# A gated graph network on one core: the state turned by VectorE blocks and a round trip through DRAM

## The chip, the core and the metric

The kernel runs on one core of a Trainium2 chip. The metric is the device time of one execution in microseconds. A core has TensorE (PE in the profile; its weight loads are PEld), VectorE (DVE), ScalarE (ACT), GpSimd (POOL) and SyncE (SP). Each works off its own queue in order, and they meet at semaphores. The DMA engines are shared by all issuers.

## What is computed

`x` is 32 x 256 x 256 (batch, nodes, features), `adj` 256 x 256, the weights `w3`, `w4`, `w5` are 256 x 512, `u3` and `u5` 256 x 256, all in float32:

```python
h = jnp.maximum(_layernorm(x, axis=-1), 0.0)
for _ in range(3):
    a_in = jnp.einsum('nm,bmd->bnd', adj, h)
    a_out = jnp.einsum('nm,bmd->bnd', adj, h)
    av = jnp.concatenate([a_in, a_out], axis=-1)
    z = sigmoid(_lin(av, w3_w, w3_b) + _lin(h, u3_w, u3_b))
    r = sigmoid(_lin(av, w4_w, w4_b) + _lin(h, u3_w, u3_b))
    hv = tanh(_lin(av, w5_w, w5_b) + _lin(r * h, u5_w, u5_b))
    h = (1.0 - z) * h + z * hv
out = x + h
```

Both adjacency inputs are the same matrix, so the kernel adds the two halves of each `w` once (`fold`) and multiplies with 256 x 256 matrices.

## The kernel before

**Tiling.** A group is two batch entries, 512 columns (`COLS`). There are 16 groups, worked on as two streams `s` of 8 rounds with 3 steps each: 48 slots `q`, and slot `j` of a round's six belongs to stream `j % 2`. Features lie on partitions in two chunks of 128 (index `c`, `k` or `o`); the states are `h_t` and, for the first step, `h0_t`, 128 x 1024 per stream. The loop body holds six slots, `j` = 2 to 7, and runs 7 times; slots 0 and 1 stand before it and the last four behind it.

**Precision.** Every operand is split into a rounded part and a remainder (`_hi`, `_lo`; ACT copies the first, DVE subtracts for the second), and each product takes three matmuls per chunk: `hi*hi`, `lo*hi`, `hi*lo` (`product`, L571 to L585). One product of a matrix with a state is 12 matmuls of 512 columns over two PSUM banks.

**A slot on PE before** (`slot`, from L649): the product with `u3` of the state (`z_ps`, kept by ACT as `shared`, since z and r both need it); `aggregate` (adj times the state, 24 matmuls of 256 columns, into `agg_ps`); `close_cand` for the slot before (`u5` times `rh`, added into `cand_ps`); `w3` into `z_ps`; `w4` into `r_ps`; `turn_state`; `w5` into `cand_ps`.

**Two layouts.** `aggregate` needs the state with nodes on partitions (`nat_hi`, `nat_lo`), the other products need features there. The update yields features on partitions, so `turn_state` (L625) turns the new `h_t` with eight 128 x 128 transposes on PE into `agg_ps`, from where ACT (L382) and DVE (L503) write `nat_hi` and `nat_lo` for the next slot. The normalised input `h0_rows` lies the other way round; `turn_first` (L636) turns it with eight more PE transposes for each group, and ACT copies the result into `h0_t` (L323).

**The update.** DVE forms `r_pre` (L489), ACT the sigmoid `r_gate` (L372), DVE `rh` (L508), ACT `rh_hi` (L387), DVE `rh_lo` (L515); these feed `close_cand` one slot later. ACT takes tanh of `cand_ps` (L335), DVE multiplies by `z_gate` (L452) and adds `kept_h` (L457): the new state. `state_hi` and `state_lo` (L326, L440) follow for the next product with `u3`. In the last step of a group (`last_step`) DVE adds the residual instead (`add_residual`, L471). SP copies `x_in` to `x_kept_rows` for it, refills `x_in` and stores `out_rows`.

**Order.** All orders are written out by hand in the five `slot` functions; nothing is scheduled by a tool. In two slots of a round DVE also takes the statistics of a coming group (`layernorm_stats`, `j` = 2, 3), and in two ACT normalises it (`normalise`, L309, `j` = 3, 4).

Of the kernel before, what the change touches and what calls it, by code (L numbers as in the profile page):

```python
# [5 lines left out]
F32 = mybir.dt.float32  # L6
# [13 lines left out]
def gated_graph_network(nc, x, adj, w3_w, w3_b, u3_w, u3_b, w4_w, w4_b, w5_w, w5_b, u5_w, u5_b, out):  # L20

# [18 lines left out]
    assert KC == 2 and NC == 2 and COLS == 512 and GROUPS % STREAMS == 0 and STREAMS == 2  # L43


    x_groups = x.rearrange("(g b) (c p) d -> g p b c d", b=GB, p=P)
    out_groups = out.rearrange("(g b) (c p) d -> g p b c d", b=GB, p=P)

    with ExitStack() as ctx:
# [17 lines left out]
        bias_rows = sb("bias_rows", [P, P])  # L67
        bias_cols = sb("bias_cols", [P, 10])
# [19 lines left out]

        nat_hi = per_stream("nat_hi", [P, RC, D], F32R)
        nat_lo = per_stream("nat_lo", [P, RC, D], F32R)  # L90
        h0_t = per_stream("h0_t", [P, KC, COLS])
# [4 lines left out]
        shared = per_stream("shared", [P, KC, COLS])  # L96
        z_gate = per_stream("z_gate", [P, KC, COLS])
        not_z = sb("not_z", [P, KC, COLS])
        kept_h = per_stream("kept_h", [P, KC, COLS])
        agg_hi = sb("agg_hi", [P, KC, COLS], F32R)  # L100
        agg_lo = sb("agg_lo", [P, KC, COLS], F32R)
        r_pre = sb("r_pre", [P, KC, COLS])
        r_gate = sb("r_gate", [P, KC, COLS])
        rh = sb("rh", [P, KC, COLS])
# [3 lines left out]
        z_cand = sb("z_cand", [P, KC, COLS])  # L108

# [9 lines left out]

# [3 lines left out]
        out_rows_free = [sem(f"out_rows_free{s}") for s in range(STREAMS)]  # L123
# [7 lines left out]
        bias_turned = sem("bias_turned")  # L131
        bias_copied = sem("bias_copied")
# [9 lines left out]
        x_kept = [sem(f"x_kept{s}") for s in range(STREAMS)]  # L142
        out_done = sem("out_done")

# [17 lines left out]
        not_z_done = sem("not_z_done")  # L162
        kept_done = sem("kept_done")
        z_cand_done = sem("z_cand_done")
        h_done = sem("h_done")
        state_hi_done = sem("state_hi_done")
# [4 lines left out]
        def count(q, c):  # L171

            return 2 * q + (c + 1)

        def whole(q):

            return q + 1

        def run_slots(eng, slot):

            slot(0, 0, -1, True, True)
            slot(1, 1, 0, False, True)
            with nc.Fori(0, ROUNDS - 1, engines=(eng.engine,), hint_back_edge=True) as i:
                for j in range(STREAMS, TPR + STREAMS):
                    slot(TPR * i + j, j, i, False, True)
# [6 lines left out]

            return j % STREAMS, (j // STREAMS) % STEPS


        def prep_bank(n, c):
            return (z_ps, r_ps, cand_ps, r_ps, cand_ps, agg_ps)[n][c][:, 0:256]  # L200

        block = ctx.enter_context(nc.Block())


        @block.sync
        def _(sp):
# [4 lines left out]
            def load_mat(m):  # L211
                sp.dma_start(rows[m][:], sources[m].rearrange("(c p) k -> p c k", p=P)).then_inc(mat_loaded[m], 16)

            for s in range(STREAMS):
                sp.sem_inc(out_rows_free[s], 16)
            load_x(0, 0)
            load_mat("u3")
            sp.wait_ge(blank_set, 2)
            for n, b in enumerate((w3_b, u3_b, w4_b, w5_b, u5_b)):
                sp.dma_start(bias_rows[KC * n:KC * (n + 1), :], b.rearrange("(c p) -> c p", p=P)  # L220
                             ).then_inc(bias_loaded, 16)
            load_mat("w4")
# [4 lines left out]
            def keep_x(s, i):  # L227

                sp.wait_ge(x_loaded[s], 16 * i + 16)
                sp.dma_start(x_kept_rows[s][:], x_in[s][:]).then_inc(x_kept[s], 16)  # L230

            def refill(g, s, i):

                sp.wait_ge(mean_var_done, g - 1)
                sp.wait_ge(h0_done, g - 1)
                sp.wait_ge(x_kept[s], 16 * i)
                load_x(g, s)

            def store(g, s):
                sp.wait_ge(out_done, 2 * g + 2)  # L240
                sp.dma_start(out_groups[g], out_rows[s][:].rearrange("p (b c) d -> p b c d", b=GB)
                             ).then_inc(out_rows_free[s], 16)
# [489 lines left out]
```

## Time and profile before

| | us |
|---|---|
| median of 3 runs (888.95 to 890.05) | 889.32 |
| span of the profiled execution, first to last instruction | 885.5 |
| PE busy in it, 4569 matmuls | 868.6 |
| PE weight loads | 733.2 |
| DVE busy | 598.5 |
| ACT busy | 569.5 |
| POOL busy | 27.4 |

The profile is one execution. Its span is 3.8 us under the median of the runs, which also hold what lies before the first and behind the last instruction. Times in it are counted from the span's start. Matmuls are pipelined: one shows as about 0.40 us for 512 columns, though the next starts 0.23 us later, so a stretch of PE is read by the distance of two starts. A line of groups gives the busy time, the mean of one instruction in ns, and the idle time just ahead of it with what ended it.

### The profile page before, as it was taken

To read this page: it belongs to the slowest core of one execution; us is meant where nothing else is said; L and a number is where in the kernel's file an instruction comes from. 1 tells how busy PE (TensorE), PEld (TensorE's weight loads), DVE (VectorE), ACT (ScalarE), POOL (GpSimd) and SP (SyncE) were. 2 spreads that over 40 slices of the span, in tenths; PEclk is the share of its full clock that TensorE was granted. 3 is DMA by queue.
4 is the path that set the end of the run, shared out by engine and by line. 5 is a ranking of instruction groups with operands and counts; after the bars stand their busy time and mean duration, and the time that the engine had idled before them with its cause. 6 is when DMAs were issued, how large, how long until landed. Compare 5 with 4: busy or idle time off the path is not lost.

```text
span 885.5 us, 12317 instructions
## 1 busy us (share of the span) xinstructions
PE 868.6 (98%) x4569; PEld 733.2 (83%) x4569; DVE 598.5 (68%) x902; ACT 569.5 (64%) x926; POOL 27.4 (3%) x73
## 2 busy tenths in 40 slices
PE   5999999999999999999999999999999999999997
PEld 4888888888888888888888888888888888888885
DVE  5567666676577666767676776767766677666666
ACT  6666666666665676556765577656675667666653
POOL 2000000010000100000000000000000000000000
PEclk9999999999999999999999999999999999999999
DMA  6000022000220002200021000300012000110001
GB/s 225 25 1 1 1 72 71 0 0 0 71 71 0 0 0 71 71 0 0 0 85 57 0 0 4 114 24 0 0 47 95 0 0 0 47 47 1 1 1 48
DMA packets 20881, 27.71 MB, mean 31 GB/s; under 512 B 890, under 2 KB 18052, under 8 KB 20868
## 3 DMA queue, kind: packets, MB, share of 16 engines
q1 hardware_dynamic: 20324, 26.75, 8.6%
q10 hardware_dynamic: 544, 0.79, 0.3%
q8 instruction: 9, 0.15, 0.1%
q14 instruction: 4, 0.03, 0.0%
HBM read 10.75 MB, written 8.39 MB: 22 GB/s over the span
## 4 chain that ended last, share of the span: by engine, by line
PE 97%; DVE 1%; DMA 1%; ACT 0%; issue 0%; DVEq 0%; SPq 0%
PE z_ps L576 10%; PE z_ps L582 10%; PE z_ps L578 10%; PE cand_ps L578 10%; PE cand_ps L576 10%; PE cand_ps L582 10%; PE agg_ps L612 5%; PE r_ps L576 5%; PE agg_ps L616 5%; PE r_ps L578 5%; PE agg_ps L613 5%; PE r_ps L582 5%; PE agg_ps L632 5%; PE agg_ps L642 1%; DMA rows_u<-in_L_gnn_u_w_dram 1%
## 5 line engine op out<-in xcount | busy, mean ns | idle before, releaser
L480 DVE TENSOR_TENSOR agg_lo<-agg_ps,agg_hi 128x512 fp32r<-128x512 f32 x96 | 66.4, 692 | 92.9 <-ACT agg_hi L347 92.9
L335 ACT ACTIVATE cand<-cand_ps,gate_bias 128x512 f32<-128x512 f32 x96 | 66.2, 690 | 73.7 <-PE cand_ps L582 73.7
L347 ACT ACTIVATE agg_hi<-agg_ps 128x512 fp32r<-128x512 f32 x96 | 57.7, 601 | 71.7 <-PE agg_ps L616 71.7
L489 DVE TENSOR_TENSOR r_pre<-r_ps,shared 128x512 f32<-128x512 f32 x96 | 66.0, 687 | 48.9 <-PE r_ps L582 46.8
L612 PE MATMUL agg_ps<-adj_hi,nat_hi 128*128 128x256 f32 x384 | 98.6, 279 | 0.0
L613 PE MATMUL agg_ps<-adj_lo,nat_hi 128*128 128x256 f32 x384 | 98.4, 279 | 0.0
L440 DVE TENSOR_TENSOR state_lo<-h_t,state_hi 128x1024 fp32r<-128x1024 f32 x48 | 58.8, 1226 | 53.9 <-ACT state_hi L326 53.9
L452 DVE TENSOR_TENSOR z_cand<-z_gate,cand 128x512 f32<-128x512 f32 x96 | 66.2, 690 | 37.2 <-ACT cand L335 37.2
L354 ACT ACTIVATE z_gate<-z_ps,gate_bias 128x512 f32<-128x512 f32 x96 | 66.2, 689 | 38.7 <-PE z_ps L582 37.5
L372 ACT ACTIVATE r_gate<-r_pre,gate_bias 128x512 f32<-128x512 f32 x96 | 69.3, 722 | 28.7 <-DVE r_pre L489 28.7
L387 ACT ACTIVATE rh_hi<-rh 128x512 fp32r<-128x512 f32 x96 | 59.2, 632 | 42.9 <-DVE rh L508 42.9
L344 ACT ACTIVATE shared<-z_ps 128x512 f32<-128x512 f32 x96 | 55.4, 593 | 44.9 <-PE z_ps L582 44.9
L576 PE MATMUL cand_ps<-agg_hi,w_hi 128*128 128x512 f32 x192 | 79.7, 415 | 0.0
L576 PE MATMUL r_ps<-agg_hi,w_hi 128*128 128x512 f32 x192 | 77.1, 401 | 0.0
L576 PE MATMUL z_ps<-agg_hi,w_hi 128*128 128x512 f32 x192 | 75.9, 396 | 0.2 <-ACT agg_hi L347 0.2
L576 PE MATMUL z_ps<-state_hi,u_hi 128*128 128x512 f32 x192 | 76.1, 396 | 0.0
L578 PE MATMUL z_ps<-agg_hi,w_lo 128*128 128x512 f32 x192 | 76.0, 396 | 0.0
L578 PE MATMUL r_ps<-agg_hi,w_lo 128*128 128x512 f32 x192 | 76.0, 396 | 0.0
L578 PE MATMUL cand_ps<-rh_hi,u_lo 128*128 128x512 f32 x192 | 75.9, 395 | 0.0
L578 PE MATMUL cand_ps<-agg_hi,w_lo 128*128 128x512 f32 x192 | 75.9, 395 | 0.0
L616 PE MATMUL agg_ps<-adj_hi,nat_lo 128*128 128x256 f32 x384 | 75.9, 279 | 0.0
L578 PE MATMUL z_ps<-state_hi,u_lo 128*128 128x512 f32 x192 | 75.8, 395 | 0.0
(89 smaller groups left out, 1876.6 us busy)
## 6 DMA issues: line engine op xcount, KB each, us to landing
x_in<-in_x_dram SPq DMA_DIRECT2D x16, 512.0 KB, 3.5
x_kept_rows<-x_in SPq DMA_DIRECT2D x16, 512.0 KB, 3.8
out_dram<-out_rows SPq DMA_DIRECT2D x15, 512.0 KB, 2.9
rows_w<-in_L_gnn_w_w_dram SPq DMA_DIRECT2D x2, 512.0 KB, 6.6
rows_w<-in_L_gnn_w_w_dram ACTq DMA_DIRECT2D x1, 512.0 KB, 6.3
rows_u<-in_L_gnn_u_w_dram SPq DMA_DIRECT2D x2, 256.0 KB, 6.9
out_dram<-out_rows SPq DMA_DIRECT2D x2, 256.0 KB, 2.2
rows_adj<-in_adj_dram ACTq DMA_DIRECT2D x1, 256.0 KB, 3.9
```

Source lines behind the costliest of these rows:

```text
L335: nc.scalar.activation(cand[:, c], cand_ps[c][:], ACT.Tanh, bias=gate_bias[:, 2, c:c + 1]).then_inc(cand_done, 1)
L354: nc.scalar.activation(z_gate[s][:, c], z_ps[c][:], ACT.Sigmoid, bias=gate_bias[:, 0, c:c + 1])
L372: nc.scalar.activation(r_gate[:, c], r_pre[:, c], ACT.Sigmoid, bias=gate_bias[:, 1, c:c + 1]).then_inc(r_done, 1)
L452: nc.vector.tensor_tensor(z_cand[:, c], z_gate[s][:, c], cand[:, c], ALU.mult).then_inc(z_cand_done, 1)
L480: nc.vector.tensor_tensor(agg_lo[:, c], agg_ps[c][:], agg_hi[:, c].bitcast(F32), ALU.subtract).then_inc(agg_lo_done, 1)
L489: nc.vector.tensor_tensor(r_pre[:, c], r_ps[c][:], shared[s][:, c], ALU.add).then_inc(r_pre_done, 1)
L576: pe.matmul(bank[:], hi[m][:, k, rows_o], part_hi[:, k], start=opens and k == 0, stop=False, skip_group_check=True)
L578: pe.matmul(bank[:], lo[m][:, k, rows_o], part_hi[:, k], start=False, stop=False, skip_group_check=True)
L582: mm = pe.matmul(bank[:], hi[m][:, k, rows_o], part_lo[:, k], start=False, stop=k == KC - 1, skip_group_check=True)
L612: pe.matmul(dst, nat_hi[s][:, rc, cols_d], hi["adj"][:, c], start=c == 0, stop=False)
L613: pe.matmul(dst, nat_hi[s][:, rc, cols_d], lo["adj"][:, c], start=False, stop=False)
L616: mm = pe.matmul(dst, nat_lo[s][:, rc, cols_d], hi["adj"][:, c], start=False, stop=c == NC - 1)
```

## The change

PE no longer turns states inside the slots. DVE transposes the 32 x 32 blocks of the new `h_t` into `h_blocks` (`blocks_of_h`: two instructions of 128 x 512 in each slot). SP writes them to a DRAM tensor `h_scratch` with four DMAs, one for each quadrant of 32 partitions (128 KB each), waits until all four have landed, and reads the tensor back with one DMA of 512 KB into `h_rows`, where nodes are on partitions (`turn_rows`). ACT and DVE form `nat_hi` and `nat_lo` from `h_rows`, and DVE the residual. The normalised input goes the same way in the other direction (`first_blocks`, `turn_first`, `h0_blocks`, `h0_scratch`, `h0_t`), except for the very first group, which PE still turns; PE also still turns the last state behind the last slot. Since a block transpose with the two feature chunks interleaved numbers features `2f + c`, `u3` and `u5` are loaded and turned to match.

The order of a slot changes too. PE: `close_cand` of the slot before comes first, then `aggregate`, `u3`, `w4`, `w3`, `w5`. ACT begins with the tanh of the slot before, DVE with its update and the block transposes, ahead of `agg_lo`; the z sigmoids and `nat_hi` move to a slot's end, and with them `nat_lo`, `kept_h`, the residual and the next group's `state_lo` on DVE. The residual reads `x` from DRAM again into `x_out`. The halves of several 128 x 1024 operations become two of 128 x 512. The prologue loads the matrices with rows `2p + c`, evicts whole 512-column banks, and takes the second group's statistics at its end.

PE, the second slot (slot 1), words of before: the transposes stand between the products with `w4` and `w5`.

```order
L578 MATMUL r_ps<-agg_hi,w_lo 128x512
L582 MATMUL r_ps<-agg_lo,w_hi 128x512 x2
L632 MATMUL agg_ps<-identity,h_t 128x128 x8
L576 MATMUL cand_ps<-agg_hi,w_hi 128x512
L578 MATMUL cand_ps<-agg_hi,w_lo 128x512
```

The same engine after, from the end of slot 0 into slot 1:

```order
L589 MATMUL cand_ps<-agg_hi,w_lo 128x512
L593 MATMUL cand_ps<-agg_lo,w_hi 128x512 x2
L587 MATMUL cand_ps<-rh_hi,u_hi 128x512
L589 MATMUL cand_ps<-rh_hi,u_lo 128x512
L587 MATMUL cand_ps<-rh_hi,u_hi 128x512
```

The eight transposes are gone, and the product with `u5` (`rh_hi`, `rh_lo`) follows directly on the one with `w5`.

DVE, from slot `j` = 5 into slot 6, before (names with their numbers; the digit is the stream or the bank):

```order
L515 TENSOR_TENSOR rh_lo<-rh,rh_hi 128x1024
L446 TENSOR_TENSOR kept_h1<-not_z,h_t1 128x1024
L480 TENSOR_TENSOR agg_lo<-agg_ps0,agg_hi 128x512
L480 TENSOR_TENSOR agg_lo<-agg_ps1,agg_hi 128x512
L452 TENSOR_TENSOR z_cand<-z_gate1,cand 128x512
L457 TENSOR_TENSOR h_t1<-kept_h1,z_cand 128x512
```

And after:

```order
L523 TENSOR_TENSOR kept_h<-not_z,h_t1 128x512 x2
L526 ISA
L527 REGISTER_ALU
L530 TENSOR_TENSOR x_out0<-h_rows,x_out0 128x512 x2
L454 TENSOR_TENSOR state_lo0<-h0_t0,state_hi0 128x512 x2
L461 TENSOR_TENSOR cand<-z_gate,cand 128x512
L464 TENSOR_TENSOR h_t1<-kept_h,cand 128x512
L461 TENSOR_TENSOR cand<-z_gate,cand 128x512
L464 TENSOR_TENSOR h_t1<-kept_h,cand 128x512
L469 STREAM_TRANSPOSE h_blocks<-h_t1 128x4x4x32 x2
L481 TENSOR_TENSOR agg_lo<-agg_ps0,agg_hi 128x512
```

Between `kept_h` and `agg_lo` there are now ten operations (the x2 rows are two each) where there were none.

SP, slots `j` = 4 and the start of 5, after (before, SP had a store, a copy and a refill in each of two slots of a round, nothing in the others):

```order
L237 DMA h_scratch<-h_blocks 32x4x256 x4
L239 ISA
L240 DMA h_rows<-h_scratch 128x1024
L244 REGISTER_ALU
L246 DMA h0_scratch<-h0_blocks 32x4x256 x4
L248 REGISTER_ALU
L249 DMA h0_t0<-h0_scratch 128x1024
L235 ISA
```

Two round trips stand one behind the other on this queue in slots 4 and 5 of a round, one in the others.

The core of the diff (`count(q, c)` is `2q + c + 1`; `by_quadrant`, `first_state`, `landed_rows` and `in_order` are views of a tile in runs of 32 or 64 elements):

```diff
+            def turn_rows(p):
+                sp.wait_ge(h_blocks_done, count(p, KC - 1))
+                for a in range(QD):
+                    sp.dma_start(h_scratch[:, :, a].rearrange("m i e -> i m e"),
+                                 h_blocks[QP * a:QP * (a + 1)]).then_inc(h_spilled, 16)
+                sp.wait_ge(h_spilled, SPILL * (p + 1))
+                sp.dma_start(h_rows[:].rearrange("p a e -> p (a e)"),
+                             h_scratch.rearrange("m i a e -> (m i) (a e)")).then_inc(h_landed, 16)
...
+            def slot(q, j, i, first, more):
+                back, back_t = place(j - 1)
+                last_step = back_t == STEPS - 1
+                if j == 2 and more:
+                    for s in range(STREAMS):
+                        refill(STREAMS * i + (STREAMS + s), s)
+                if j in (3, 4):
+                    load_residual(STREAMS * i + (j - 3), j - 3, i)
+                if not first:
+                    turn_rows(q - 1)
+                if j in (4, 5) and more:
+                    turn_first(STREAMS * i + (STREAMS + j - 4), j - 4)
+                if first:
+                    turn_first(1, 1)
+                if last_step and not first:
+                    store(STREAMS * i + back, back)
+
...
+                u_next = STREAMS * i + (STREAMS + back)
+                if not first:
+                    update_cand(q - 1)
...
-                if not first:
-                    update_cand(q - 1)
+                if first:
+                    normalise(1, 1)
+                if not last_step:
+                    for c in range(KC):
+                        act.wait_ge(h_done, count(q - 1, c))
+                        nc.scalar.activation(state_hi[back][:, c], h_t[back][:, c], ACT.Copy).then_inc(state_hi_done, 1)
...
                 if not first:
-                    act.wait_ge(kept_done, whole(q - 1))
+                    act.wait_ge(kept_done, count(q - 1, KC - 1))
+                    act.wait_ge(z_cand_done, count(q - 1, KC - 1))
                 z_sigmoids(0)
+                if last_step and more:
+                    first_rows_hi(u_next, back)
                 if not last_step:
-                    act.wait_ge(h_done, count(q - 1, KC - 1))
-                    state_hi_whole(h_t[back], back)
+                    act.wait_ge(h_landed, TURN * q)
+                    for b in range(GB):
+                        nc.scalar.activation(in_order(nat_hi[back][:, NC * b:NC * (b + 1)]), landed_rows(b),
+                                             ACT.Copy).then_inc(nat_hi_done, 1)
...
+            def blocks_of_h(p, s):
+                for c in range(KC):
+                    dve.wait_ge(h_done, count(p, c))
+                    nc.vector.transpose(h_blocks[:].rearrange("p m (r j k) -> p k r m j", r=RC, k=KC)[:, c],
+                                        by_quadrant(h_t[s][:, c])).then_inc(h_blocks_done, 1)
...
+                if not first:
+                    update(q - 1, back)
+                    blocks_of_h(q - 1, back)
                 for c in range(KC):
                     dve.wait_ge(agg_hi_done, count(q, c))
                     nc.vector.tensor_tensor(agg_lo[:, c], agg_ps[c][:], agg_hi[:, c].bitcast(F32),
                                             ALU.subtract).then_inc(agg_lo_done, 1)
-                if not first:
-                    update(q - 1, back)
...
+                if first:
+                    first_blocks(1, 1)
+                if j in (4, 5) and more:
+                    dve.wait_ge(h0_landed, TURN * (STREAMS * i + (STREAMS + j - 5)))
+                    first_blocks(STREAMS * i + (STREAMS + j - 4), j - 4)
...
+                        nc.vector.tensor_tensor(in_order(nat_lo[back][:, NC * b:NC * (b + 1)]), landed_rows(b),
+                                                in_order(nat_hi[back][:, NC * b:NC * (b + 1)].bitcast(F32)),
                                                 ALU.subtract).then_inc(nat_lo_done, 1)
                 for c in range(KC):
-                    dve.wait_ge(r_done, count(q, c))
-                    nc.vector.tensor_tensor(rh[:, c], r_gate[:, c], old[:, c], ALU.mult).then_inc(rh_done, 1)
+                    dve.wait_ge(z_done, count(q, c))
+                    nc.vector.tensor_tensor(by_quadrant(kept_h[:, c]), by_quadrant(not_z[:, c]), old(c),
+                                            ALU.mult).then_inc(kept_done, 1)
+                if last_step and not first:
+                    dve.wait_ge(residual_loaded[back], 16 * i + 16)
+                    dve.wait_ge(h_landed, TURN * q)
+                    for b in range(GB):
+                        mine = in_order(x_out[back][:, NC * b:NC * (b + 1)])
+                        nc.vector.tensor_tensor(mine, landed_rows(b), mine, ALU.add).then_inc(out_done, 1)
                 if last_step and more:
-                    first_rows_lo(q + 1, back)
...
             def slot(q, j, i, first, more):
                 s, t = place(j)
-                back, back_t = place(j - 1)
-                last_step = back_t == STEPS - 1
-                shared_product(q, s, first)
-                if j >= TPR:
-                    pe.wait_ge(out_done, 2 * (STREAMS * i + s) + 2)
                 if first:
-                    pe.wait_ge(mat_lo_set, 2 * len(MATS))
+                    pe.wait_ge(mat_lo_set, 1)
+                    pe.wait_ge(h0_t_saved, 2)
+                else:
+                    close_cand(q - 1)
                 aggregate(q, s)
-                if not first:
-                    close_cand(q - 1)
+                if first:
+                    pe.wait_ge(mat_lo_set, 2)
                 for o in range(KC):
-                    pe.wait_ge(shared_saved, count(q, o))
-                    product(z_ps[o], "w3", o, agg_hi, agg_lo, waits(agg_hi_done, q, o), waits(agg_lo_done, q, o),
-                            False, z_mm)
-                if last_step and more:
-                    turn_first(STREAMS * i + (STREAMS + back), back)
+                    if not first:
+                        pe.wait_ge(z_done, count(q - 1, o))
+                    product(z_ps[o], "u3", o, state_hi[s], state_lo[s], waits(state_hi_done, q, o),
+                            waits(state_lo_done, q, o), True, shared_mm)
+                if first:
+                    pe.wait_ge(mat_lo_set, 4)
                 for o in range(KC):
                     if not first:
                         pe.wait_ge(r_pre_done, count(q - 1, o))
                     product(r_ps[o], "w4", o, agg_hi, agg_lo, waits(agg_hi_done, q, o), waits(agg_lo_done, q, o),
                             True, r_mm)
-                if not first:
-                    if last_step and more:
-                        pe.wait_ge(h0_t_saved, 2 * (STREAMS * i + (STREAMS + back)) + 2)
-                    turn_state(q - 1, back, agg_ps)
+                for o in range(KC):
+                    pe.wait_ge(shared_saved, count(q, o))
+                    product(z_ps[o], "w3", o, agg_hi, agg_lo, waits(agg_hi_done, q, o), waits(agg_lo_done, q, o),
+                            False, z_mm)
+                if first:
+                    pe.wait_ge(mat_lo_set, 6)
                 for o in range(KC):
                     if not first:
                         pe.wait_ge(cand_done, count(q - 1, o))
                     product(cand_ps[o], "w5", o, agg_hi, agg_lo, waits(agg_hi_done, q, o),
                             waits(agg_lo_done, q, o), True, None)
-
-            pe.wait_ge(identity_set, 1)
 
```

## Rows read from the trace of the kernel before

**Rows 1.** The page: busy time by engine, and PE and PEclk in 40 slices.

```profile
PE 868.6 (98%) x4569; PEld 733.2 (83%) x4569; DVE 598.5 (68%) x902; ACT 569.5 (64%) x926; POOL 27.4 (3%) x73
...
PE   5999999999999999999999999999999999999997
...
PEclk9999999999999999999999999999999999999999
```

**Rows 2.** The waits: engine, line, whom for, us in total, times, longest.

```profile
DVE agg_lo L480 <- ACT agg_hi L347: 92.9, 96, 2.2
...
PE z_ps L576 <- ACT agg_hi L347: 0.2, 1, 0.2
```

**Rows 3.** Timeline of one slot, PE: start us, us, engine, line, operation.

```profile
301.20 0.40 PE L576 MATMUL z_ps<-state_hi,u_hi 128*128 128x512 f32 x1
...
304.00 0.28 PE L612 MATMUL agg_ps<-adj_hi,nat_hi 128*128 128x256 f32 x1
...
306.80 0.40 PE L576 MATMUL cand_ps<-rh_hi,u_hi 128*128 128x512 f32 x1
...
318.86 0.40 PE L576 MATMUL z_ps<-state_hi,u_hi 128*128 128x512 f32 x1
```

**Rows 4.** The chain in order of time, three sets of transposes: start us, us, what.

```profile
315.36 0.87 PE agg_ps L632 x8
...
330.22 0.87 PE agg_ps L642 x8
...
333.88 0.87 PE agg_ps L632 x8
```

**Rows 5.** Groups of instructions by form: xcount, busy us, mean ns.

```profile
L632 PE MATMUL agg_ps<-identity,h_t 128*128 128x128 f32 x376 | 48.7, 272 | 0.0
...
L642 PE MATMUL agg_ps<-identity,h_rows 128*128 128x128 f32 x128 | 17.4, 282 | 0.0
```

**Rows 6.** Timeline, the update of a state on ACT and DVE.

```profile
308.40 0.69 ACT L335 ACTIVATE cand<-cand_ps,gate_bias 128x512 f32<-128x512 f32 x1 [0.79 <-PE cand_ps L582]
...
309.12 0.69 DVE L452 TENSOR_TENSOR z_cand<-z_gate,cand 128x512 f32<-128x512 f32 x1 [0.79 <-ACT cand L335]
...
311.32 0.69 DVE L457 TENSOR_TENSOR h_t<-kept_h,z_cand 128x512 f32<-128x512 f32 x1
...
316.68 1.29 DVE L503 TENSOR_TENSOR nat_lo<-agg_ps,nat_hi 128x512 fp32r<-128x512 f32 x2 [0.59 <-ACT nat_hi L382]
```

**Rows 7.** Groups by form, on DVE and ACT.

```profile
L508 DVE TENSOR_TENSOR rh<-r_gate,h_t 128x512 f32<-128x512 f32 x96 | 61.8, 683 | 0.4 <-ACT r_gate L372 0.4
...
L440 DVE TENSOR_TENSOR state_lo<-h_t,state_hi 128x1024 fp32r<-128x1024 f32 x48 | 58.8, 1226 | 53.9 <-ACT state_hi L326 53.9
...
L309 ACT ACTIVATE h_rows<-x_in,shift,inv_std 128x256 f32<-128x256 f32 x64 | 33.1, 589 | 0.0
```

**Rows 8.** The page's DMA issues: KB of one, median us from issue to landing.

```profile
x_in<-in_x_dram SPq DMA_DIRECT2D x16, 512.0 KB, 3.5
...
out_dram<-out_rows SPq DMA_DIRECT2D x15, 512.0 KB, 2.9
rows_w<-in_L_gnn_w_w_dram SPq DMA_DIRECT2D x2, 512.0 KB, 6.6
...
out_dram<-out_rows SPq DMA_DIRECT2D x2, 256.0 KB, 2.2
```

**Rows 9.** Timeline of SP's queue: issues that follow each other.

```profile
139.93 0.39 SPq L241 DMA_DIRECT2D out_dram<-out_rows  x1
140.37 0.52 SPq L230 DMA_DIRECT2D x_kept_rows<-x_in  x1
```

**Rows 10.** Timeline, prologue and tail.

```profile
17.36 0.48 PE L576 MATMUL z_ps<-state_hi,u_hi 128*128 128x512 f32 x1
...
875.05 0.40 PE L576 MATMUL cand_ps<-rh_hi,u_hi 128*128 128x512 f32 x1
...
877.94 0.68 DVE L452 TENSOR_TENSOR z_cand<-z_gate,cand 128x512 f32<-128x512 f32 x1
```

More of the change, by code:

```diff
@@ L225, in _ @@
             load_mat("u5")
[L227 to L242, printed above, removed]
@@ new lines, in turn_first @@
+            def turn_first(u, s):
+                sp.wait_ge(h0_blocks_done, KC * u)
+                for m in range(QD):
+                    sp.dma_start(h0_scratch[:, :, m].rearrange("a i e -> i a e"),
+                                 h0_blocks[QP * m:QP * (m + 1)]).then_inc(h0_spilled, 16)
+                sp.wait_ge(h0_spilled, SPILL * u)
+                sp.dma_start(h0_t[s][:].rearrange("p m e -> p (m e)"),
+                             h0_scratch.rearrange("a i m e -> (a i) (m e)")).then_inc(h0_landed, 16)
@@ L487, in r_sum, with old @@
+                if first:
[3 more added lines that the diff above has]
+                    first_blocks(STREAMS * i + (STREAMS + j - 4), j - 4)
+                def old(c):
+                    return first_state(s, c) if t == 0 else by_quadrant(h_t[s][:, c])
+                for c in range(KC):
                     dve.wait_ge(r_mm, count(q, c))
                     dve.wait_ge(shared_saved, count(q, c))
-                    nc.vector.tensor_tensor(r_pre[:, c], r_ps[c][:], shared[s][:, c], ALU.add).then_inc(r_pre_done, 1)
@@ L491, in slot @@
-                if not last_step:
-                    state_lo_whole(q + 1, h_t[back], back)
-                r_sum(0)
+                    nc.vector.tensor_tensor(r_gate[:, c], r_ps[c][:], shared[:, c], ALU.add).then_inc(r_pre_done, 1)
+                for c in range(KC):
+                    dve.wait_ge(r_done, count(q, c))
+                    nc.vector.tensor_tensor(by_quadrant(r_gate[:, c]), by_quadrant(r_gate[:, c]), old(c),
+                                            ALU.mult).then_inc(rh_done, 1)
@@ L494, in slot @@
+                if j in (2, 3) and more:
+                    layernorm_stats(j - 2, i + 2)
+                    dve.wait_ge(stats_done, STREAMS * i + j + 1)
+                dve.wait_ge(rh_hi_done, count(q, KC - 1))
+                nc.vector.tensor_tensor(rh_lo[:], r_gate[:], rh_hi[:].bitcast(F32), ALU.subtract).then_inc(rh_lo_done, 1)
+                if j in (2, 3) and more:
+                    layernorm_mean_var(j - 2)
                 if last_step and more:
-                    state_lo_whole(q + 1, h0_t[back], back)
@@ L496, in slot @@
-                r_sum(1)
-                if not first and last_step and more:
-                    add_residual(STREAMS * i + back, q - 1, back, i)
+                    first_rows_lo(q + 1, back)
                 if not last_step:
@@ new lines, in _ @@
+            mat_lo(4)
+            mat_lo(5)
+            layernorm_stats(1, 1)
+            dve.wait_ge(stats_done, 2)
+            layernorm_mean_var(1)
+            run_slots(slot, dve)
+            update(LAST, STREAMS - 1)
+            dve.wait_ge(residual_loaded[1], 16 * ROUNDS)
+            for b in range(GB):
+                dve.wait_ge(turned_mm, b + 1)
+                mine = x_out[1][:, NC * b:NC * (b + 1)].rearrange("p c (f k) -> p c k f", k=KC)
+                nc.vector.tensor_tensor(mine, agg_ps[b][:].rearrange("p (c k f) -> p c k f", c=NC, k=KC), mine,
+                                        ALU.add).then_inc(out_done, 1)
```

359 lines of the change are left out of this document (161 added, 198 removed).

## The prediction

> **What bounds the kernel now.** I read the page first: PE is busy 98% of the span, in every slice but the first and last at 9 tenths, with the clock granted in full; DVE and ACT have 64 to 68% [rows 1]. A busy PE need not be the limit, so the waits come next: PE stands in that view with one wait of 0.2 us between prologue and tail, while the other engines wait for each other and for PE all the time (DVE 92.9 us ahead of `agg_lo` alone) [rows 2]. The timeline confirms it: one slot, from `u3` to the next `u3`, is 318.86 - 301.20 = 17.66 us; a product of 12 matmuls takes 304.00 - 301.20 = 2.80, the 24 of `aggregate` also 306.80 - 304.00 = 2.80 [rows 3]. Five products and one `aggregate` are 16.80, and the other 0.86 to 0.87 is the set of eight transposes, which stands with 0.87 in the chain that ended last [rows 4]. So PE is the bound, and what it issues is what the kernel costs, as long as nobody is late for it.
>
> **What goes.** A slot with `turn_first` too is 333.88 - 315.36 = 18.52 long, 0.86 more than 17.66 [rows 4]: the second set isn't hidden either. The sets: 376 matmuls on L632 are 47 sets in slots, 128 on L642 are 16, one of them in the prologue [rows 5]. 47 + 15 = 62 sets at 0.87 = **-53.9 us**.
>
> **What comes, on a timetable.** Let T = 0 be PE's start of a slot after, at `close_cand`. PE then reaches `aggregate` at 2.8, `u3` at 5.6, `w4` at 8.4, `w3` at 11.2, `w5` at 14.0, the next slot at 16.8. A consumer begins 0.2 us behind the bank's last start (306.80 + 1.40 for a bank, tanh at 308.40) [rows 3, 6]. The first tanh runs at 1.6, `z_cand` starts at 2.3. From there to the end of the second `h_t` is 311.32 + 0.69 - 309.12 = 2.9 [rows 6]. Two DVE operations that don't need each other follow at 0.60 (1.29 for two) [rows 6].
>
> *Block transposes.* The trace has none. No operation of 512 elements is cheaper than 0.68; one of 1024 takes 1.23 [rows 7]. So one transpose costs 0.68 to 1.23; a gain is excluded, since these instructions are new. I take 0.69, the row of equal size, as they move one tensor only. Then they end at T = 6.4 and the two `agg_lo` at 7.0 and 7.6. PE needs these at its fifth and sixth matmul of `w4`, 9.3 and 9.6: the cover is 2 us, or `z_cand` may start as late as T = 4.2. In a plain slot the transposes cost nothing.
>
> *The Trainium skill, "VectorE: DVE Perf Modes", section "Rules for kernel authors", speaks against this edit: it sends a 128 x 128 transpose to TensorE where PSUM will do as its destination.* Here it did go to PSUM, but the rows show PE without idle time and DVE with a third of the span free, so an operation taken off PE is worth more than it costs. The page's section "The three transpose paths" gives 311 ns for 128 x 128 in bf16 in blocks; four times that is an estimate of 1.24 us for 512 columns, and by it the second case below would be the result.
>
> *The round trip.* SP's issues follow at 0.44 and take up to 0.52 [rows 9]; the fourth starts 1.5 behind the first. A store lands 2.2 to 2.9 after its issue, a load of 512 KB 3.5 [rows 8]. With 0.2 for two semaphores: 0.2 + 1.5 + 2.2 to 2.9 + 3.5 = 7.4 to 8.1 us, landed at T = 13.8 to 14.5. ACT asks for it behind rh_hi and the first z sigmoids, at 15.4: nobody waits. The bound above is the prologue's 6.6 for both legs [rows 8], 14.9 us in all; I take the steady rows, since those 6.6 stood in a crowd of loads. The limit comes from the loop it closes: landing, `nat_hi` 1.1, z sigmoids 1.3, tanh 0.7, then 4.1 to the end of the next transposes, 7.2 altogether, must fit in 16.8. So up to **9.6 us** is free. A second round trip behind it in slots 4 and 5 ends at about T = 21.5, ahead of the next one's 23.2. The residual's load and two refills are issued behind the previous round trip, at T below 0, and land before 6.4.
>
> *The crowded slots.* ACT normalises at the end of slots 3 and 4 (4 x 0.589, overlapped 2.07) [rows 7]: its second z pair ends at 17.6, so tanh of the next slot starts at 19.7 and `z_cand` at T = 3.6, in slot 5 at 4.1. At the end of slots 5 and 6 DVE has `nat_lo`, `kept_h`, residual and the next `state_lo`, eight operations, the last over at about 20.7: `z_cand` at T = 3.9. All lie under 4.2, by 0.1 to 0.6. That cover is thin: I put 0.3 us per round on it, **+2.1 us** in 7 rounds.
>
> *Reordering on PE.* `close_cand` at the head needs rh_hi at 16.8 and rh_lo at 17.7; the timetable has them at 14.2 and 15.5 (16.9 where the statistics stand ahead). The same 60 + 24 matmuls are issued. `w3` needs `shared`, ready from 8.3 on. Zero, covered by 0.8 us at the least.
>
> *Prologue.* Before, PE begins slot 0 at 17.36 with `u3` [rows 10]. After, it begins with `aggregate` at about 16.5, but ACT normalises the second group ahead of `shared`, and those statistics are DVE's last work there: about 1.6 us late for `w3`. Both ways slot 2 is reached alike within 0.3, its transposes already counted above: **+0.3**, with -2 to +4 for what I can't see of the loads.
>
> *Tail.* From 875.05 on PE closes and waits [rows 10]; DVE started its last `z_cand` at 877.94, T = 2.9, behind the residual. After, `kept_h` and the residual end at T = 3.5: **+0.6**.
>
> **Sum.** 885.5 - 53.9 + 2.1 + 0.3 + 0.6 = 834.6 for the span; the 3.8 between this span and the median of the runs goes on top: **838.4 us**.
>
> **The rivals.**
>
> *DVE is late for PE.* For it: the thin covers, and 1.23 as upper bound for a transpose; strided views might slow others too. Against it: the equal-sized rows. At 1.23 a pair costs 1.1 more, the limit for `z_cand` falls from 4.2 to 3.1, plain slots at 2.3 still hold, but slots 4 to 7 are late by 0.5 + 1.0 + 0.8 + 0.8, and the pairs for `h0_blocks` add about 1: some 4 per round, 28 in 7. 838.4 - 2.1 + 28 = 864; half of it, where only some operations are slower, 850.
>
> *The round trip paces the slots.* Every us above 9.6 is paid in the 32 slots that turn a state for `nat_hi`. At 10.3 it is 32 x 0.7 = 22, 860. For it: four stores that must all be confirmed before the load may start, each from a quarter of the partitions, a form that the trace doesn't show. The Trainium skill, "DMA: Bandwidth & Descriptors", section "Anatomy of one DMA", says that the confirmation of a write is most of a DMA's fixed cost and heaviest towards HBM. The steady rows don't bear it out: the store lands sooner than the load [rows 8].
>
> *Slower than before.* The same place beyond a point: the gain is used up at 53 / 32 = 1.65 us over the limit, a round trip of 11.3. At 12.0 the time is 838 + 77 = 915; at the bound of 14.9 it is about 1008. Decided by whether both legs keep their steady landing.
>
> *The edit doesn't relieve PE.* The transposes might only have filled gaps that remain, so 889. The 18.52 against 17.66 speaks against it; hardly any chance.
>
> **Chances.** The covers hold, 834 to 844: 0.60. DVE late, 844 to 868: 0.22. Round trip between 9.6 and 11.2, 845 to 887: 0.12. Slower: 0.05. No change: 0.01. The range takes the first two and the lower part of the third, 833 to 866; the bounds of prologue and transposes lie in it. About 0.2% is what a measurement of this kernel can tell from no change. Faster 0.94, same 0.01, slower 0.05.
>
> **What the profile after would show.** Right: two starts of `u3` 16.80 us apart in plain slots; no group with `identity` and `h_t` on PE but the tail's eight; a STREAM_TRANSPOSE mean near 690 ns; 7.4 to 8.1 us from the last transpose to the landing of `h_rows`; ACT's wait ahead of `nat_hi` naming ACT or nothing rather than the DMA. Wrong: PE waiting for `agg_lo` in slots 4 to 7 (first rival), or ACT waiting for `h_rows` and PE for `nat_lo` or `agg_lo` in most slots (second and third). A granted clock under full speed, should gaps open on PE, is not in any of these sums and would make all of them too low.

## The result and the profile after

| | us | median | ratio to before | 95% interval |
|---|---|---|---|---|
| before | 888.95 to 890.05 | 889.32 | | |
| changed | 832.87 to 833.59 | 833.49 | 0.937 | 0.9357 to 0.9383 |

The forecast was 838.4. The changed kernel is 4.9 us faster than that, a tenth more gain than was worked out. Its profiled execution has a span of 831.6 us, 53.9 less than the 885.5 of before. The page of the changed kernel, its busy times, PE's row and clock, the DMA share, the traffic and the DMA issues (KB of one, us from issue to landing), answers to [rows 1, 8]:

```profile
PE 816.2 (98%) x4072; PEld 682.0 (82%) x4072; DVE 671.3 (81%) x1114; ACT 546.2 (66%) x938; POOL 38.1 (5%) x73
...
PE   5999999999999999999999999999999999999997
...
PEclk9999999999999999999999999999999999999999
...
q1 hardware_dynamic: 71296, 91.78, 36.6%
...
L587 PE MATMUL cand_ps<-rh_hi,u_hi 128*128 128x512 f32 x192 | 75.8, 395 | 0.0
...
h_scratch<-h_blocks SPq DMA_DIRECT2D x248, 128.0 KB, 2.4
h_rows<-h_scratch SPq DMA_DIRECT2D x47, 512.0 KB, 3.3
x_in<-in_x_dram SPq DMA_DIRECT2D x16, 512.0 KB, 5.8
```

PE is as full as before with 497 matmuls fewer (62 sets of eight are 496); DVE took 72.8 us of work and stands at 81%. The timeline of PE in the changed kernel (start us, us, engine, line, operation) answers to [rows 3]. A slot now begins with `close_cand`:

```profile
300.59 0.40 PE L587 MATMUL cand_ps<-rh_hi,u_hi 128*128 128x512 f32 x1
...
303.39 0.28 PE L613 MATMUL agg_ps<-adj_hi,nat_hi 128*128 128x256 f32 x1
...
306.19 0.39 PE L587 MATMUL z_ps<-state_hi,u_hi 128*128 128x512 f32 x1
...
317.39 0.40 PE L587 MATMUL cand_ps<-rh_hi,u_hi 128*128 128x512 f32 x1
...
821.62 0.40 PE L587 MATMUL cand_ps<-rh_hi,u_hi 128*128 128x512 f32 x1
```

317.39 - 300.59 = 16.80: six times 2.80 and nothing else. That holds for every slot of the loop: the plain ones lost 0.86 us, and those that were 18.52 lost both of their sets, 1.72. The 46 slots from 48.59, where slot 2 begins, to 821.62 take 773.03, which is 46 x 16.80 + 0.2. The waits of the changed kernel (us in total, times, longest) answer to [rows 2]. These are the largest of ACT and DVE, and the only one of PE itself inside the slots; it lies in slot 1:

```profile
ACT r_gate L371 <- DVE r_gate L501: 107.1, 88, 2.6
ACT agg_hi L359 <- PE agg_ps L617: 67.2, 94, 0.9
DVE r_gate L501 <- PE r_ps L593: 51.8, 64, 2.4
...
PEld r_ps L593 <- DVE agg_lo L481: 1.7, 3, 0.9
...
PE r_ps L593 <- DVE agg_lo L481: 0.4, 1, 0.4
```

No line names ACT waiting for `h_rows`. The round trip in slot 6, from the changed kernel's timeline; slot 6 begins on PE at 115.79, so T is the time less that. It answers to [rows 6, 9]:

```profile
119.76 0.68 DVE L461 TENSOR_TENSOR cand<-z_gate,cand 128x512 f32<-128x512 f32 x1
...
122.56 1.30 DVE L469 STREAM_TRANSPOSE h_blocks<-h_t 128x512 f32<-128x512 f32 x2
123.78 1.25 DVE L481 TENSOR_TENSOR agg_lo<-agg_ps,agg_hi 128x512 fp32r<-128x512 f32 x2
...
123.88 1.77 SPq L237 DMA_DIRECT2D h_scratch<-h_blocks  x4
127.56 0.34 SPq L240 DMA_DIRECT2D h_rows<-h_scratch  x1
...
131.07 1.15 ACT L337 ACTIVATE nat_hi<-h_rows 128x512 fp32r<-128x512 f32 x2
```

The transposes end at 123.86, the load is issued at 127.56 and lands 3.3 later (the median of the page) at 130.9: 7.0 us. Where a second round trip follows on the queue, in slots 4 and 5, the load took 3.5 to 4.0 us instead of 3.1 to 3.5; in slot 4 of the first round the trip is 93.35 + 3.7 - 89.65 = 7.4. ACT reaches `nat_hi` at 131.07 with its own queue full until then. `z_cand` (here `cand<-z_gate,cand`) starts at T = 3.97, and `agg_lo` is over at T = 9.24, 0.3 ahead of PE's sixth matmul of `w4`: the thin cover held. The groups by form (xcount, busy us, mean ns, idle before) price the new instruction:

```profile
L469 DVE STREAM_TRANSPOSE h_blocks<-h_t 128x512 f32<-128x512 f32 x94 | 61.1, 688 | 0.0
...
L440 DVE STREAM_TRANSPOSE h_blocks<-h_rows 128x512 f32<-128x512 f32 x30 | 19.4, 685 | 2.9 <-ACT h_rows L329 2.9
```

### The profile page after: what moved, and what is told of

Read it like the earlier page. It is cut to its first block, busy times and chain, and to the rows that moved or that the text cites. A ratio compares the mean times of both kernels' runs of the same rounds, so it can differ in the third digit from the quotient of the medians.

```text
span 831.6 us, 11968 instructions
## 1 busy us (share of the span) xinstructions
PE 816.2 (98%) x4072; PEld 682.0 (82%) x4072; DVE 671.3 (81%) x1114; ACT 546.2 (66%) x938; POOL 38.1 (5%) x73
## 3 DMA queue, kind: packets, MB, share of 16 engines
q1 hardware_dynamic: 71296, 91.78, 36.6%
## 4 chain that ended last, share of the span: by engine, by line
PE 94%; DVE 2%; DMA 1%; ACT 1%; POOL 0%; SPq 0%; issue 0%; DVEq 0%; POOLq 0%
PE cand_ps L587 11%; PE cand_ps L593 11%; PE cand_ps L589 10%; PE z_ps L587 10%; PE z_ps L593 10%; PE z_ps L589 10%; PE r_ps L593 5%; PE r_ps L587 5%; PE r_ps L589 5%; PE agg_ps L614 5%; PE agg_ps L613 5%; PE agg_ps L617 5%; DMA x_in<-in_x_dram 1%; ACT h_rows L329 1%; DMA h_t<-h_scratch 0%; DVE h_t L464 0%
## 5 line engine op out<-in xcount | busy, mean ns | idle before, releaser
L371 ACT ACTIVATE r_gate<-r_gate,gate_bias 128x512 f32<-128x512 f32 x96 | 68.7, 724 | 107.1 <-DVE r_gate L501 107.1
L501 DVE TENSOR_TENSOR r_gate<-r_ps,shared 128x512 f32<-128x512 f32 x96 | 65.3, 686 | 51.9 <-PE r_ps L593 51.8
L461 DVE TENSOR_TENSOR cand<-z_gate,cand 128x512 f32<-128x512 f32 x96 | 66.1, 688 | 33.4 <-ACT cand L347 31.4
L347 ACT ACTIVATE cand<-cand_ps,gate_bias 128x512 f32<-128x512 f32 x96 | 64.5, 689 | 38.1 <-PE cand_ps L593 38.1
L510 DVE TENSOR_TENSOR rh_lo<-r_gate,rh_hi 128x1024 fp32r<-128x1024 f32 x48 | 58.8, 1225 | 24.2 <-ACT rh_hi L375 23.7
L587 PE MATMUL cand_ps<-agg_hi,w_hi 128*128 128x512 f32 x192 | 75.8, 395 | 0.0
L587 PE MATMUL cand_ps<-rh_hi,u_hi 128*128 128x512 f32 x192 | 75.8, 395 | 0.0
L464 DVE TENSOR_TENSOR h_t<-kept_h,cand 128x512 f32<-128x512 f32 x96 | 66.5, 692 | 10.0
L614 PEld LDWEIGHTS agg_ps<-adj_lo,nat_hi 128*128 128x128 f32 x384 | 72.3, 188 | 2.2
```

Source lines behind the costliest of these rows:

```text
L347: nc.scalar.activation(cand[:, c], cand_ps[c][:], ACT.Tanh, bias=gate_bias[:, 2, c:c + 1]).then_inc(cand_done, 1)
L371: nc.scalar.activation(r_gate[:, c], r_gate[:, c], ACT.Sigmoid, bias=gate_bias[:, 1, c:c + 1]).then_inc(r_done, 1)
L461: nc.vector.tensor_tensor(cand[:, c], z_gate[:, c], cand[:, c], ALU.mult).then_inc(z_cand_done, 1)
L464: nc.vector.tensor_tensor(h_t[s][:, c], kept_h[:, c], cand[:, c], ALU.add).then_inc(h_done, 1)
L501: nc.vector.tensor_tensor(r_gate[:, c], r_ps[c][:], shared[:, c], ALU.add).then_inc(r_pre_done, 1)
L510: nc.vector.tensor_tensor(rh_lo[:], r_gate[:], rh_hi[:].bitcast(F32), ALU.subtract).then_inc(rh_lo_done, 1)
```

## The experiments

The theory: PE's instructions set the end, and both new paths, blocks on DVE and the round trip, lie under covers. The rivals: the gain comes from the new order and not from the work taken off PE; DVE or the round trip paces the slots. All edits are made to the changed kernel. Times are medians, with lowest and highest.

**1. Eight transposes back on PE, dead, between `w3` and `w5`.** In 47 slots, nobody reads their result:

```diff
+                else:
+                    for k in range(KC):
+                        pe.wait_ge(h_done, count(q - 1, k))
+                        for b in range(GB):
...
+                                pe.transpose(agg_ps[b][:, at:at + P],
+                                             h_t[1 - s][:, k, N * b + P * c:N * b + P * (c + 1)], identity[:])
```

> The changed kernel, with the eight PE transposes of the new state put back between w3 and w5 of each of 47 slots; their result in agg_ps is read by nobody, so the output stays the reference's. Theory (PE is the bound and the transposes' own issue time was the gain): slots of 16.80 us become 17.67, +47 x 0.87 = 41 us, about 874. Rival (the gain came from the new order of the slot, or from what the transposes made others wait for): the time stays near 833.5.

Measured 873.66 (873.41 to 873.91). One slot of this kernel on PE:

```profile
102.61 0.40 PE L587 MATMUL cand_ps<-rh_hi,u_hi 128*128 128x512 f32 x1
...
116.61 1.04 PE L660 MATMUL agg_ps<-identity,h_t 128*128 128x128 f32 x8
...
120.27 0.40 PE L587 MATMUL cand_ps<-rh_hi,u_hi 128*128 128x512 f32 x1
```

120.27 - 102.61 = 17.66, and (873.66 - 833.49) / 47 = 0.85 us per set, the 0.87 of [rows 4] to 2%. The work taken off PE is the gain: these 47 sets are 40.2 of the 55.8 us. The other 15 weren't put back; their price is read from the slots that went from 18.52 to 16.80.

**2. The order without its new head.** `close_cand` behind `aggregate`, and on ACT and DVE the update behind `agg_hi` and `agg_lo`:

```diff
-                if not first:
-                    update(q - 1, back)
-                    blocks_of_h(q - 1, back)
...
+                if not first:
+                    update(q - 1, back)
+                    blocks_of_h(q - 1, back)
```

> The changed kernel with the old place of close_cand: PE aggregates first, then closes the candidates, and ACT and DVE take agg_hi and agg_lo ahead of tanh and update. Theory (the head place buys the round trip its time): the update starts 2.8 us later in the slot and aggregate needs nat_lo 2.8 us earlier, so the landing at about T = 16.2 gives nat_lo at 17.5 where 16.8 is wanted; PE waits for nat_lo some 0.75 us in 32 slots, +24 us, about 858 (845 to 875). Rival (the place of close_cand is indifferent, since PE issues the same work): 833.5.

Measured 872.11 (870.39 to 873.83): the mechanism was right, its size read too low, 24.5 expected and 38.6 measured. The waits of this kernel, then one slot's timeline:

```profile
PEld agg_ps L613 <- DVE nat_lo L518: 44.5, 32, 3.1
...
PE agg_ps L613 <- DVE nat_lo L518: 30.5, 32, 2.7
...
171.12 1.15 ACT L392 ACTIVATE nat_hi<-h_rows 128x512 fp32r<-128x512 f32 x2 [0.83 <-DMA h_rows<-h_scratch]
...
172.54 0.39 PE L613 MATMUL agg_ps<-adj_hi,nat_hi 128*128 128x256 f32 x1 [0.68 <-DVE nat_lo L518]
...
180.57 1.30 DVE L469 STREAM_TRANSPOSE h_blocks<-h_t 128x512 f32<-128x512 f32 x2
```

The loop closes through the trip: 1.42 from `nat_hi` to `aggregate`, 180.57 + 1.30 - 172.54 = 9.33 to the end of the transposes, 7.0 of trip: 17.8, and the plain state-turning slots are 17.6 to 18.0. Slot 4 of a round, whose trip of 7.4 to 8.0 has the second round trip right behind it, is 18.1 to 18.8. Near the end of the profiled execution (873.83) one trip took 9.0, PE waited 2.7 us for it, and the mean granted clock from 790 to 795 was 0.66. Of the 55.8 us gained, 38.6 hang on having `close_cand` ahead of the 2.8 us of `aggregate`, with the update ahead of `agg_hi` and `agg_lo`. So the rival of the order is half right: it takes nothing off PE, but the round trip fits only because of it.

**3. Each block transpose of `h_t` twice** (into a spare tile first):

```diff
+        spare_blocks = sb("spare_blocks", [P, QD, RUN])
...
+                    nc.vector.transpose(spare_blocks[:].rearrange("p m (r j k) -> p k r m j", r=RC, k=KC)[:, c],
+                                        by_quadrant(h_t[s][:, c]))
```

> The changed kernel with each block transpose of h_t issued twice, first into a spare tile: two more of 0.69 us on DVE in 47 slots, ahead of agg_lo. Theory (DVE has about 2 us of cover in plain slots and a few tenths in slots 4 to 7 of a round): plain slots keep 16.80, slots 4 to 7 wait for agg_lo by 0.45 + 0.45 + 0.9 + 0.85 us, 2.7 in a round, 19 in 7, about 852. Rival 1 (the cover is larger than read): 833.5. Rival 2 (DVE paces the slots everywhere): 47 x 1.25 = 59, about 892.

Measured 862.53 (862.17 to 862.89). The waits of this kernel:

```profile
PEld r_ps L596 <- DVE agg_lo L484: 35.0, 58, 2.0
...
PE r_ps L596 <- DVE agg_lo L484: 11.9, 22, 1.6
```

Plain slots stay at 16.80; `j` = 4 to 7 are longer by 0.41, 1.33, 1.01 and 1.01, 3.76 in a round and 26.3 in 7, and slot 1 by 2.7. In slot 1 some 1.6 of that is the clock: behind a PE gap of 1.6 us the mean granted clock from 42 to 46 was 0.57, and matmuls of 512 columns followed at 0.43 us instead of 0.23. With 1.2 us more on DVE the cover of 2 us holds in the slots where the prediction said so and fails in `j` = 4 to 7. The expectation's slots were right and its size too low, 18.5 of the 29 us: it had 2.7 per round, the first rival of the prediction 3.1 on the same slots, and 3.76 were measured.

**4. Four stores more, ahead of the real ones,** to a spare tensor, all waited for together:

```diff
+                    sp.dma_start(spare[:, :, a].rearrange("m i e -> i m e"),
+                                 h_blocks[QP * a:QP * (a + 1)]).then_inc(spare_spilled, 16)
...
+                sp.wait_ge(spare_spilled, SPILL * (p + 1))
```

> The changed kernel with four more stores of h_blocks, into a spare DRAM tensor, issued ahead of the four that matter; all eight are waited for before the load. The round trip grows from 7.0 to about 8.8 us, 512 KB more are written in each slot. Theory (up to 9.6 us are free): within 3 us of 833.5. Rival (the round trip is already what the slots wait for, or DRAM traffic costs the engines something): 1.8 us in 32 slots, +58 us, about 891.

Measured 850.43 (849.47 to 851.4), 17 us over the changed kernel where at most 3 were expected: a miss. The waits of this kernel, then its timeline:

```profile
DVE nat_lo L524 <- ACT nat_hi L398: 47.9, 28, 3.2
ACT nat_hi L398 <- DMA h_rows<-h_scratch: 43.3, 32, 2.7
...
PEld r_ps L599 <- DVE agg_lo L487: 17.6, 22, 1.6
...
276.89 1.30 DVE L475 STREAM_TRANSPOSE h_blocks<-h_t 128x512 f32<-128x512 f32 x2
...
287.22 1.15 ACT L398 ACTIVATE nat_hi<-h_rows 128x512 fp32r<-128x512 f32 x2 [0.45 <-DMA h_rows<-h_scratch]
...
294.90 1.30 DVE L475 STREAM_TRANSPOSE h_blocks<-h_t 128x512 f32<-128x512 f32 x2
...
305.92 1.15 ACT L398 ACTIVATE nat_hi<-h_rows 128x512 fp32r<-128x512 f32 x2 [1.65 <-DMA h_rows<-h_scratch]
```

In plain slots the trip is 8.9 to 9.3 us, here 287.22 - (276.89 + 1.30) = 9.03, and they are still 16.80, as the limit of 9.6 says. Most of the loss sits in one slot of a round, `j` = 5, with 18.2 to 18.65: 12.3 of the 16.1 us by the spans lie in the seven rounds. Ahead of it two things meet. ACT, late for `nat_hi` because of the trip, still has the four `normalise` ahead of its tanh, so the rest of the loop is 294.90 + 1.30 - 287.22 = 9.0 instead of 7.2; that puts the limit there at 16.8 - 9.0 = 7.8. And the trip in slot 4, whose load has the second round trip right behind it on the queue, is 305.92 - 296.20 = 9.7. Of the remainder 0.4 lies ahead of slot 2, 1.2 in the last four slots and 2.3 behind the last `close_cand`; the cause of these 2.3 is open.

**5. The same eight stores with `normalise` moved ahead of the r sigmoids,** so that it lies beside the trip:

```diff
+                if more and j in (STEPS, STEPS + 1):
+                    normalise(STREAMS * i + (STREAMS + j - STEPS), j - STEPS)
...
-                if more and j in (STEPS, STEPS + 1):
-                    normalise(STREAMS * i + (STREAMS + j - STEPS), j - STEPS)
```

> The kernel with eight stores in each round trip, with ACT's normalise moved from the end of slots 3 and 4 to the idle time ahead of the r sigmoid. There the round trip takes 9.7 us from the last transpose to the landing, and PE lost 1.7 us only in slot 5 of a round. Theory (a late landing is free up to 9.6 in a plain slot, but only up to 7.5 where a normalise of 2.1 stands between it and the next tanh): the loss in slot 5 goes, about 836. Rival (the loss comes from the extra DRAM traffic in the crowded slots): 850 stays.

Measured 837.72 (837.37 to 838.07), where 836 was expected. Every slot of the loop is 16.80 again. What is left against the changed kernel, 4.6 us by the spans, is 1.0 ahead of slot 2, 1.2 in the last four slots and 2.4 behind the last `close_cand`, the open remainder of experiment 4. ACT still waits for `h_rows` 43.9 us in total, as in experiment 4, and DRAM traffic is the same: only the link in the chain differs, and the rest of the loop is 7.2 in every slot of the rounds.

**6. The spare stores waited for before the real ones begin:**

```diff
+                for a in range(QD):
+                    sp.dma_start(spare[:, :, a].rearrange("m i e -> i m e"),
+                                 h_blocks[QP * a:QP * (a + 1)]).then_inc(spare_spilled, 16)
+                sp.wait_ge(spare_spilled, SPILL * (p + 1))
```

> The changed kernel with four stores into a spare tensor that are waited for before the four real ones are issued: a round trip of about 7.0 + 3.7 = 10.7 us instead of 7.0. Theory (every us above 9.6 is paid in the 32 slots that turn a state for aggregate, and above 7.5 where normalise stands behind it): 32 x 1.1 = 35, and some 10 to 15 for the slots with normalise, about 880 (870 to 890). Rival (the extra time hides somewhere else): under 851, the run with eight stores at once.

Measured 913.64 (912.2 to 915.07), 1.0282 times before (1.0232 to 1.0333): the slower rival, made real. The expectation, 870 to 890, missed: it had 46 us over the changed kernel, and 80 were measured. The waits of this kernel, then its timeline:

```profile
DVE nat_lo L524 <- ACT nat_hi L398: 119.8, 32, 7.3
ACT nat_hi L398 <- DMA h_rows<-h_scratch: 115.0, 32, 6.7
...
277.40 1.30 DVE L475 STREAM_TRANSPOSE h_blocks<-h_t 128x512 f32<-128x512 f32 x2
...
282.48 1.76 SPq L243 DMA_DIRECT2D h_scratch<-h_blocks  x4
286.14 0.34 SPq L246 DMA_DIRECT2D h_rows<-h_scratch  x1
...
289.51 1.15 ACT L398 ACTIVATE nat_hi<-h_rows 128x512 fp32r<-128x512 f32 x2 [3.65 <-DMA h_rows<-h_scratch]
...
307.48 1.15 ACT L398 ACTIVATE nat_hi<-h_rows 128x512 fp32r<-128x512 f32 x2 [3.64 <-DMA h_rows<-h_scratch]
309.68 2.08 ACT L335 ACTIVATE h_rows<-x_in,shift,inv_std 128x256 f32<-128x256 f32 x4
...
327.61 1.15 ACT L398 ACTIVATE nat_hi<-h_rows 128x512 fp32r<-128x512 f32 x2 [3.07 <-DMA h_rows<-h_scratch]
```

The trip is 289.51 - 278.70 = 10.8. From one `nat_hi` to the next it is 307.48 - 289.51 = 17.97, so the rest of the loop takes 7.2, the number that the prediction had. With `normalise` it is 327.61 - 307.48 = 20.13: a rest of 8.98 and a trip of 11.15. A round's slots are about 17.9, 17.9, 19.6, 20.3, 17.7, 17.1, 9.4 to 10.3 over six times 16.80. That is 69.1 us in the seven rounds, and 12.8 more lie in the last four slots, of 81.7 by the spans. The expectation had 1.1 us for each of the 32 waits, 4.4 in a round, and 1 to 2 more in a round for `normalise`; measured, the two slots behind it are 2.8 and 3.5 over instead of the 2.2 and those 1 to 2, and the two that follow add 0.9 and 0.3. The granted clock also fell: its mean over the span was 0.990 against 0.998, and from 318 to 322, behind a PE gap of 1.39 us, it was 0.57. Four slots hold such a stretch, two of them among the last four. In the rounds the slots behind made most of it up (110.7 and 111.1 us for these two rounds, 110.2 to 110.8 for the others); in the last four its share wasn't separated.

**7. The prologue.** The changed kernel was timed again beside two variants. One takes the last statistics of the second group behind the first fold of `w5` instead of last; the other also moves two matrix turns on PE behind the first `aggregate`:

```diff
+            layernorm_stats(1, 1)
+            dve.wait_ge(stats_done, 2)
+            layernorm_mean_var(1)
...
+                    turn_mat(4)
+                    turn_mat(5)
```

> The changed kernel itself, again, beside the three below on one chip: 833.5 within 0.5; span near 831.6.

> The changed kernel with the second group's statistics taken 3 operations earlier in DVE's prologue, behind the fold of w5. Theory (PE's only wait of any size, 1.07 us for agg_lo in slot 1, hangs on them over Pool, normalise, the round trip and the first state_hi): that wait goes, 1.1 us less than the changed kernel, 832.4. Rival (the wait hangs on the loads or on mat_lo): no change or slower by what the matrices wait.

> The run before with PE's turns of w5 and u5 moved behind the first aggregate. Theory (aggregate could start when nat_lo is there, at 13.8 of the trace of the changed kernel plus the turn of w3, and stood behind the fold of w5): slot 0 starts up to 1.7 us sooner, 831 (830.7 to 832.4). Rival (later waits in slot 0 and 1 take it back): 832.4.

| | median | lowest to highest | span, median of 5 | span profiled | ratio to before |
|---|---|---|---|---|---|
| changed | 833.71 | 833.52 to 834.21 | 831.9 | 831.8 | 0.9379 (0.9367 to 0.9392) |
| statistics earlier | 832.49 | 832.26 to 833.42 | 830.7 | 831.4 | 0.9366 (0.9353 to 0.9379) |
| and turns later | 832.01 | 831.88 to 833.26 | 830.2 | 830.1 | 0.9363 (0.935 to 0.9376) |

By medians the statistics bring 1.2 us, the 1.1 that was expected, and slot 1 falls from 17.68 to 16.80 in both traces, so its wait is gone. The turns behind `aggregate` bring 0.5 more, inside the range of 830.7 to 832.4 that was expected. The profiled executions alone would say 0.4 and 1.3: the one with the statistics earlier is 0.7 above its own median. Its first matmuls of `aggregate` (256 columns) follow each other at 0.21 us up to 18.01, those of the changed kernel at 0.12 from 17.27 on; 0.43 and 0.23 for 512 columns were the clock's two levels in experiment 3, so this execution ran its first matmuls longer at the lower one. In neither trace does PE wait for `nat_lo` there, which is complete at 14.0 to 14.1. The last kernel is 1.7 us ahead of the changed one by medians, and none of its five runs reaches the other's; the intervals of the ratios overlap. It is the best version found.

## Why the prediction was right, and where it missed

The mechanism was right, and the time fell into the range with some luck: 833.49 lies 0.5 us above its lower end, 833, and 0.5 below the 834 to 844 of the case that came true, that the covers hold. Most of the mis-sized terms erred to the same side.

- **PE as the bound, 62 sets at 0.87: right.** Slots 16.80, experiment 1 with 0.85 per set.
- **DVE stalls, +2.1: mis-sized, the term is 0.** `z_cand` of slot 6 starts at 3.97 where 3.9 was worked out, and in slot 5 at 3.49 where 4.1 was. The timetable showed 0.1 to 0.6 of cover and the term charged a stall all the same; a cover that holds costs nothing.
- **Block transpose, 0.69 out of 0.68 to 1.23: right,** 688 ns. The row of equal size was the one to take. The estimate of 1.24 us for 512 columns, from the Trainium skill ("VectorE: DVE Perf Modes", section "The three transpose paths"), isn't borne out for this float32 form; experiment 3 makes DVE pay about that duration, and gives 862.53, next to the 864 of the first rival.
- **The rule of the Trainium skill to give a 128 x 128 transpose to TensorE** ("VectorE: DVE Perf Modes", section "Rules for kernel authors") would have cost here at least what experiment 1 shows, 40 us, since PE had no idle time and DVE did.
- **Round trip, 7.4 to 8.1: 7.0.** The stores took 2.4, the load 3.3 and not 3.5; only where a second one follows, in slots 4 and 5, is the trip about 7.4. What the prediction cites from the Trainium skill ("DMA: Bandwidth & Descriptors", section "Anatomy of one DMA") on the confirmation of a write is told there of DMAs that GpSimd issues; all of these are issued by SP, and at equal size, 512 KB, the store to DRAM (`out_dram`) landed in 2.9 us and the load in 3.3.
- **Its limit of 9.6: right for plain slots, overlooked elsewhere.** The step "ACT asks for it behind rh_hi and the first z sigmoids" leaves out that at the end of slots 3 and 4 `normalise` stands between a late `nat_hi` and the tanh. Experiments 4 and 6 put the limit at 7.8 there. It didn't change the result, but the trip of 7.4 in slot 4 lies under that limit by 0.4, and not by the 1.5 to 2.2 that 9.6 against 7.4 to 8.1 left. The price of the second and third rival was wrong with it: "32 x 0.7, 860 at a trip of 10.3" and a break-even at 11.3, while 10.8 was already 2.8% slower than before. The granted clock fell there too, behind PE gaps, as the prediction's last sentence said it might, but a round with such a stretch is under 1 us longer than one without.
- **Prologue, +0.3: mis-sized, -0.1.** `aggregate` of slot 0 began at 16.46, as worked out. Slot 2 begins at 48.59 against 50.47 before, 1.88 earlier; two sets explain 1.74 of it. The wait for late statistics was found, 1.07 us in slot 1 and in another place than said.
- **Tail, +0.6: mis-sized, -0.5.** From the last `close_cand` to the end it is 831.6 - 821.62 = 9.98 against 885.5 - 875.05 = 10.45. The residual was worked out to end at T = 3.5 and ended at 1.7 (822.02 + 1.29). The last `z_cand` stands behind it and started at T = 2.3 as in a plain slot, waiting for ACT, where it was 2.9 before:

```profile
822.02 1.29 DVE L530 TENSOR_TENSOR x_out<-h_rows,x_out 128x512 f32<-128x512 f32 x2
823.94 0.69 DVE L461 TENSOR_TENSOR cand<-z_gate,cand 128x512 f32<-128x512 f32 x1 [0.64 <-ACT cand L347]
```

- **The 3.8 added around the span: mis-read.** Time and span of one execution differ by 1.8 us in the runs of both kernels (887.23 and 885.4, 833.4 and 831.6). The other 2.0 lay between executions: the spans of before run from 885.4 to 888.5, and the profiled one was near the shortest. This makes 1.9 of the error of 4.9. The three terms of DVE, prologue and tail are 2.1 + 0.4 + 1.1 = 3.6; against them the 60 sets between slot 2 and the last `close_cand` were worth 824.58 - 773.03 = 51.55 and not 52.2, which leaves the other 3.0. Why before spreads more isn't to be seen in the one trace of it, and stays open.

## What to carry to other kernels

When one engine is full, moving work to an engine with slack can pay even if the new path goes through DRAM, but only if the loop that the path closes is shorter than a slot: add up every link, and for each slot separately, with whatever the consumer's queue holds between the late data and the next link. Close the producer of such a trip as early in the slot as the order allows; having it ahead of 2.8 us of other matmuls was worth 38.6 us here. A cover worked out as thin but positive is zero in the sum and belongs in the range, and a profiled span is compared with its own run's time, not with a median; where two variants differ by a microsecond, go by the medians and not by the two profiled executions.

## What the runs showed of the hardware

The core's DMA share went from 8.6% to 36.6% and its traffic from 31 to 112 GB/s, and neither a matmul of 512 columns (395 ns) nor a product of twelve (2.80 us) took longer. Even with 188 more stores of 128 KB each (experiment 4) a store landed 2.4 to 2.5 us after its issue. A load of 512 KB took 3.5 to 4.0 us with four stores issued right behind it, and 3.1 to 3.5 without. Two loads of `x_in` that are issued in a row land after 5.8 us, where one alone took 3.5 before [rows 8]. A block transpose of 128 x 512 in float32 took 688 ns on DVE, as much as a TENSOR_TENSOR of that size (688 ns, `cand<-z_gate,cand`). In the rounds of the changed kernel PE waits for nobody and the granted clock stays full; in experiments 2, 3 and 6 it fell to its lower level for a stretch behind PE gaps of 2.7, 1.6 and 1.4 us, while most of the 52 waits of PE in experiment 6 passed without a fall.
